# A self-attention and ternary FFN layer: the FFN weight quantised in the first phase, W in contiguous blocks, a last strip in halves

## The edit

The host lays W out in eight contiguous blocks of [128, 1024], each loaded by one plain transfer. The FFN weight is loaded once, in chunk 1, into the buffers that held W before its cast; its magnitudes are summed in chunk 2, the scale is made in chunk 3, and the eight blocks are made ternary in chunks 3 to 6, stored as bf16 to a scratch in HBM and loaded in one transfer when the energies are done. The transposed normalised rows get a second buffer. In chunk 0 the statistics of the next rows are queued later, behind projections 5 to 7. In the first attention strip `mfin_col` and `sub` move later. The last strip takes its statistics per half, and applies, transposes, multiplies and stores in halves; `final(1)` moves behind its transposes.

```diff
--- before.py
+++ after.py
@@ -86,10 +86,11 @@
                    detect_race_conditions=False)
     x_d = nc.dram_tensor("x", [S, D], F32, kind="ExternalInput").ap()
-    wt_d = nc.dram_tensor("wt", [D, D], F32, kind="ExternalInput").ap()
+    wt_d = nc.dram_tensor("wt", [NH, P, D], F32, kind="ExternalInput").ap()
     b_d = nc.dram_tensor("b", [D], F32, kind="ExternalInput").ap()
     ft_d = nc.dram_tensor("ft", [D, D], F32, kind="ExternalInput").ap()
     out_d = nc.dram_tensor("out", [S, D], F32, kind="ExternalOutput").ap()
+    wq_d = nc.dram_tensor("wqscr", [D, D], BF16, kind="Internal").ap()
     es_d = nc.dram_tensor("escr", [S, EPITCH], F32, kind="Internal").ap()
     with contextlib.ExitStack() as ctx:
@@ -127,7 +128,8 @@
         WT = at(R_WT, NH * D, BF16, "WT")
         cmax = at(R_CM, S, F32, "cmax")
         lnb = [at(R_LN + i * 2 * KiB, D, BF16, f"lnb{i}") for i in range(2)]
-        ln1T = at(R_LN + 4 * KiB, NH * 512, BF16, "ln1T")
+        ln1T = [at(R_PT0, NH * 512, BF16, "ln1Ta"),
+                at(R_LN + 4 * KiB, NH * 512, BF16, "ln1Tb")]
         NER = 4
         ering = [at(R_ER + i * 2 * KiB, 512, F32, f"er{i}")
                  for i in range(NER)]
@@ -135,6 +137,10 @@
         xb.append(at(R_LN + 12 * KiB, D, F32, "xb3"))
         xe = [at(R_F + (16 + 4 * i) * KiB, D, F32, f"xe{i}")
               for i in range(4)]
+        absj = at(R_F + 12 * 2 * KiB, D, BF16, "absj")
+        wqb_strip = [14, 15] + [12 + 2 * c for c in range(2, NH)]
+        wqb = [at(R_F + wqb_strip[c] * 2 * KiB, D, BF16, f"wqb{c}")
+               for c in range(NH)]
         p31 = at(R_F + 28 * 2 * KiB, S, BF16, "p31")
         wqT = at(R_FT + 16 * KiB, NH * D, BF16, "wqT")
@@ -148,6 +154,7 @@
         outb = at(R_FT + 56 * KiB, D, F32, "outb")
         ln2 = at(R_FT + 60 * KiB, D, BF16, "ln2")
         ln2T = at(R_FT + 62 * KiB, D, BF16, "ln2T")
+        ln2T0 = at(R_FT + 32 * KiB, D, BF16, "ln2T0")
         out1 = [at(R_ER + i * 4 * KiB, D, F32, f"o1{i}") for i in range(2)]
         acc = at(R_XB + 4 * KiB, 16 * P, F32, "acc")
@@ -195,6 +202,7 @@
         sl_col = [Slot(mksem(f"dc{i}")) for i in range(3)]
         sl_res = [Slot(mksem(f"ds{i}")) for i in range(2)]
         sl_o = Slot(mksem("do"))
+        sl_o2 = [Slot(mksem(f"dp{i}")) for i in range(2)]
         POOL.op(lambda e, w: e.iota(
@@ -306,7 +314,8 @@
                 scale=-0.5))
         def ln_stats(s):
-            rstd_tok[s] = ln_rstd(s % 2, ln_moments(xbuf(s), s % 2, x_tok[s]))
+            t = ln_moments(xbuf(s), s % 2, x_tok[s])
+            rstd_tok[s] = ln_rstd(s % 2, t)
         def ln_apply(s):
             k = s % 2
@@ -321,12 +330,12 @@
         def xtrans(s, q=None):
             k, pos = s % 2, s % 4
-            dst = ln1T.rearrange("p (c x) -> p c x", c=NH)[
+            dst = ln1T[s // 4 % 2].rearrange("p (c x) -> p c x", c=NH)[
                 :, :, pos * P:(pos + 1) * P]
             srcs = [lnb[k][:, j * P:(j + 1) * P] for j in range(NH)]
             xtr_tok[s], ln1T_tok[s] = tpack(
                 srcs, [apply_tok[s]], q or ACT, dst, True,
-                [fproj_pe.get(s // 4 - 1)])
+                [fproj_pe.get(s // 4 - 2)])
         cast_tok = {}
@@ -335,8 +344,7 @@
         def w_load(h):
             sl_w[h].tok = SP.dma(sl_w[h], lambda e, w: e.dma_start(
-                wst[h].rearrange("p (c x) -> p c x", c=NH),
-                wt_d[:, h * P:(h + 1) * P].rearrange("(c p) x -> p c x", p=P)))
+                wst[h][:, :], wt_d[h]))
         def w_cast(h):
             cast_tok[h] = POOL.op(lambda e, w: e.tensor_copy(
@@ -350,7 +358,7 @@
                 for dc in range(NH):
                     inst = e.matmul(
                         bk[:, :], WT[:, h * D + dc * P:h * D + (dc + 1) * P],
-                        ln1T[:, dc * 512:(dc + 1) * 512],
+                        ln1T[c % 2][:, dc * 512:(dc + 1) * 512],
                         start=(dc == 0), stop=(dc == NH - 1))
                 return inst
             tp = PE.op(pe, fbank_free[h % 2], cast_tok[h],
@@ -366,6 +374,13 @@
         ftr_pe = {}
         def ftrans(s, *waits):
+            waits = list(waits)
+            if s == 12:
+                waits.append(ab_tok[NH - 1])
+            if s >= 16:
+                waits.append(q_tok[(s - 16) // 2])
+            if s in wqb_strip:
+                waits.append(wqst_tok[wqb_strip.index(s)])
             srcs = [fT[:, h * S + s * P:h * S + (s + 1) * P]
                     for h in range(NH)]
             ftr_pe[s], f_tok[s] = tpack(srcs, [fT_tok[(s // 4, NH - 1)]], ACT,
@@ -710,22 +725,60 @@
                 out_d[I * P:(I + 1) * P, :], outb[:, :]), fin_tok[(I, 1)])
-        def ft_load(i, c, free):
-            return SP.dma(sl_x[i], lambda e, w: e.dma_start(
-                xb[i][:, :], ft_d[c * P:(c + 1) * P, :]), free)
-
+        def ln2_stats0(nb):
+            src = out1[0][:, nb * 512:(nb + 1) * 512]
+            DVE.op(lambda e, w: e.bn_stats(col(BST + 6 * nb, 6), src))
+
+        def tail():
+            t = ln_rstd(0, DVE.op(lambda e, w: e.bn_aggr(
+                col(MV, 2), col(BST, 12))))
+            at_ = []
+            for nb in range(2):
+                cs = slice(nb * 512, nb * 512 + 512)
+                at_.append(DVE.op(lambda e, w, cs=cs: e.tensor_scalar(
+                    ln2[:, cs], out1[0][:, cs], col(MV), col(RSTD),
+                    ALU.subtract, ALU.mult), t, ln2T_pe[1]))
+            ev = []
+            for nb in range(2):
+                srcs = [ln2[:, j * P:(j + 1) * P]
+                        for j in range(4 * nb, 4 * nb + 4)]
+                _, t = tpack(srcs, [at_[nb]], DVE if nb else ACT,
+                             ln2T0[:, nb * 512:(nb + 1) * 512], False, [])
+                ev.append(t)
+            final(1)
+            for nb in range(2):
+                def pe(e, w, nb=nb):
+                    inst = None
+                    for c in range(NH):
+                        w(ev[c // 4])
+                        inst = e.matmul(
+                            bank[4 + nb][:, :], ln2T0[:, c * P:(c + 1) * P],
+                            wqT[:, c * D + nb * 512:c * D + (nb + 1) * 512],
+                            start=(c == 0), stop=(c == NH - 1))
+                    return inst
+                tp = PE.op(pe, mb_free[0], mc_free[0])
+                cs = slice(nb * 512, nb * 512 + 512)
+                t = DVE.op(lambda e, w, cs=cs, nb=nb: e.scalar_tensor_tensor(
+                    xres[1][:, cs], bank[4 + nb][:, :], col(SCALE),
+                    out1[0][:, cs], ALU.mult, ALU.add), tp)
+                SP.dma(sl_o2[nb], lambda e, w, cs=cs: e.dma_start(
+                    out_d[0:P, cs], xres[1][:, cs]), t)
+
+
+
+        ft_tok = {}
         ab_tok = {}
-        ft_tok = {}
-
-        def absum_load(c):
-            free = ab_tok.get(c - 3) or apply_tok[NST - 4 + c % 3]
-            ft_tok[c] = ft_load(c % 3, c, free)
+        q_tok = {}
+        wqst_tok = {}
+
+        def ft_load(c):
+            ft_tok[c] = SP.dma(sl_w[c], lambda e, w: e.dma_start(
+                wst[c][:, :], ft_d[c * P:(c + 1) * P, :]), cast_tok[c])
         def absum(c):
-            i = c % 3
             ab_tok[c] = ACT.op(lambda e, w: e.activation(
-                xb[i][:, :], xb[i][:, :], AF.Abs, bias=col(ZERO), scale=1.0,
-                accum_out=col(ABS8 + c)), ft_tok[c])
+                absj[:, :], wst[c][:, :], AF.Abs, bias=col(ZERO), scale=1.0,
+                accum_out=col(ABS8 + c)), ft_tok[c], apply_tok[7])
         def scale_prep():
             DVE.op(lambda e, w: e.reduce_sum(col(TOT), col(ABS8, 8), AXX),
@@ -733,35 +786,35 @@
             t = DVE.op(lambda e, w: e.tensor_scalar(
                 tmp[:, :], idf[:, :], 0.0, col(TOT), ALU.mult, ALU.add))
             tp = PE.op(lambda e, w: e.matmul(
-                MB[:, 0:2], tmp[:, :], col(ONE2, 2), start=True, stop=True),
-                t, fbank_free[0])
+                bank[4][:, 0:2], tmp[:, :], col(ONE2, 2), start=True,
+                stop=True), t, fbank_free[0])
             tmp_free[0] = tp
-            mb_free[0] = DVE.op(lambda e, w: e.tensor_scalar(
-                col(SCALE), MB[:, 0:1], 1.0 / (D * D), EPS, ALU.mult,
+            fbank_free[0] = DVE.op(lambda e, w: e.tensor_scalar(
+                col(SCALE), bank[4][:, 0:1], 1.0 / (D * D), EPS, ALU.mult,
                 ALU.max), tp)
             DVE.op(lambda e, w: e.tensor_scalar_mul(
                 col(HTH), col(SCALE), 0.5))
             return DVE.op(lambda e, w: e.tensor_scalar_mul(
                 col(NHTH), col(SCALE), -0.5))
-        q_tok = {}
-
-        def quant_load(c):
-            i = 2 * (c % 2)
-            free = q_tok.get(c - 2) or ab_tok[6 if i == 0 else 5]
-            ft_tok[8 + c] = ft_load(i, c, free)
-
         def quant(c):
-            i = 2 * (c % 2)
-            dst = wqT[:, c * D:(c + 1) * D]
+
+
+            dst = wqb[c]
             DVE.op(lambda e, w: e.tensor_scalar(
```

(109 more changed lines are left out.)

## The computation

```python
# per core: x is [4096, 1024] float32; W and weight are [1024, 1024]
def attn(x, W, b):
    f = einsum('sd,hd->sh', x, W) + b
    e = einsum('ih,jh->ij', f, f) + clip(abs(i - j), 0, 10) * 0.01
    return einsum('ij,jh->ih', softmax(e), f)

def ffn(x, weight):
    scale = maximum(mean(abs(weight)), 1e-5)
    w_ternary = clip(round(weight / scale), -1, 1)
    return einsum('si,oi->so', x, w_ternary * scale)

x = x + attn(layernorm(x), W, b)
x = x + ffn(layernorm(x), weight)
```

## The kernel as it stood

| | us |
|---|---|
| median of 3 runs (range) | 1062.34 (1061.44 to 1063.13) |
| the profiled execution: its time / span of its slowest core | 1061.85 / 1060.2 |
| TensorE matmul busy in that span | 1010.5 (95%) |
| VectorE busy | 567.8 (54%) |
| ScalarE busy | 468.5 (44%) |
| GpSimd busy | 158.6 (15%) |

### Profiler output for the unedited kernel

The page is one execution under the profiler, slowest core; times in us unless marked ns, Lnnn a source line. Parts: engine busy times, 40 slices in busy tenths (PEclk is TensorE's granted clock), DMA queues, the critical chain, the costliest instruction groups (busy, mean ns, idle before and its releaser), DMA issues.

```text
span 1060.2 us, 17455 instructions; the slowest of 8 cores (1051.5 to 1060.2 us)
## 1 busy us (share of the span) xinstructions
PE 1010.5 (95%) x5734; PEld 516.0 (49%) x5734; DVE 567.8 (54%) x925; ACT 468.5 (44%) x628; POOL 158.6 (15%) x160
## 2 busy tenths in 40 slices
PE   7799999999999979689999999999999999999996
PEld 6354554545454435345555555455554544545442
DVE  4445757667868467364334344344444555555532
ACT  3456655555454644534444434544334334332410
POOL 4000000000000000000101112113133242434430
PEclk9999999999999989889999999999999999999997
DMA  9523434343333643744435445356365564747210
GB/s 239 166 90 113 146 127 137 119 145 131 135 113 144 231 137 130 250 179 180 178 120 200 158 138 206 133 165 194 123 206 148 171 188 139 208 131 205 73 61 40
DMA packets 113466, 161.58 MB, mean 152 GB/s; under 512 B 5216, under 2 KB 80224, under 8 KB 111456
## 3 DMA queue, kind: packets, MB, share of 16 engines
q1 hardware_dynamic: 113344, 160.45, 46.3%
q0 software_dynamic: 32, 0.00, 0.0%
HBM read 109.06 MB, written 51.38 MB: 151 GB/s over the span
## 4 chain that ended last, share of the span: by engine, by line
PE 77%; DVE 12%; DMA 3%; ACT 3%; issue 2%; SPq 2%; DVEq 0%; ACTq 0%
PE pb L639 40%; PE pb L398 12%; PE pb L692 11%; PE pb L351 8%; PE pt L262 5%; DVE rm L423 4%; DVE cmax L427 4%; DMA xb<-ft 2%; SPq L337 2%; ACT er L415 1%; DVE lnb L313 1%; DMA xe<-x 1%; DVE st L295 1%; DVE st L296 1%; DVE wqT L760 1%
## 5 line engine op out<-in xcount | busy, mean ns | idle before, releaser
L398 PE MATMUL pb<-fT 128*128 128x512 bf16 (+3 forms) x1152 | 245.5, 369 | 0.6 <-ACT fT L361 0.6
L639 PE MATMUL pb<-f,pTa 128*128 128x512 bf16 x1024 | 237.4, 381 | 6.1 <-DVE o L651 6.1
L639 PE MATMUL pb<-f,pTb 128*128 128x512 bf16 x1024 | 237.4, 381 | 0.0
L398 PEld LDWEIGHTS pb<-fT 128*128 128x128 bf16 x1152 | 110.4, 100 | 114.9 <-issue 12.5
L639 PEld LDWEIGHTS pb<-f,pTa 128*128 128x128 bf16 x1024 | 98.4, 99 | 107.6 <-issue 8.1
L639 PEld LDWEIGHTS pb<-f,pTb 128*128 128x128 bf16 x1024 | 98.5, 99 | 101.6 <-issue 2.2
L651 DVE SCALAR_TENSOR_TENSOR o<-pb,st,xres 128x512 f32<-128x512 f32 x64 | 48.1, 751 | 155.3 <-PE pb L639 154.9
L351 PE MATMUL pb<-ln1T,WT 128*128 128x512 bf16 x512 | 115.7, 386 | 9.0 <-ACT fT L361 7.6
L692 PE MATMUL pb<-wqT,ln2T 128*128 128x512 bf16 x512 | 119.8, 388 | 4.1 <-DVE wqT L760 2.8
L415 ACT COPY er<-pb 128x512 f32<-128x512 f32 (+2 forms) x128 | 70.0, 547 | 81.2 <-PE pb L398 40.9
L423 DVE TENSOR_REDUCE rm<-er 128x1 f32<-128x512 f32 (+2 forms) x128 | 81.6, 637 | 20.7 <-ACT er L415 8.4
(11 more groups left out here) (84 smaller groups left out, 827.0 us busy)
## 6 DMA issues: line engine op xcount, KB each, us to landing
escr<-er SPq DMA_DIRECT2D x105, 256.0 KB, 2.3
xres<-x SPq DMA_DIRECT2D x32, 512.0 KB, 5.0
out<-outb SPq DMA_DIRECT2D x32, 512.0 KB, 2.9
xb<-x SPq DMA_DIRECT2D x28, 512.0 KB, 4.1
xb<-ft SPq DMA_DIRECT2D x16, 512.0 KB, 4.7
wst<-wt SPq DMA_DIRECT2D x8, 512.0 KB, 8.8
escr<-eB SPq DMA_DIRECT2D x15, 256.0 KB, 2.7
eB<-escr SPq DMA_DIRECT2D x2, 1920.0 KB, 10.8
```

Source lines behind the costliest of these rows:

```text
L398: inst = e.matmul(bk[:, 0:n], fT[:, h * S + I * P:h * S + (I + 1) * P], fT[:, h * S + c0:h * S + c0 + n], start=(h == 0), stop=(h == NH - 1))
L639: inst = e.matmul(bank[nb][:, :], pT[I % 2][:, j * P:(j + 1) * P], f_sb[:, j * D + nb * 512:j * D + (nb + 1) * 512], start=(pos == 0), sto ...
```

## On the chip

Faster: a run takes 1.6% less time than it did.

The changed kernel takes 1046.61 us (median of four, 1044.65 to 1047.46), the kernel before 1062.74 us on the same chip: a ratio of 0.9843, 95% interval [0.9821, 0.9866], so 16 us faster where 31 were forecast. On the chip of the experiments with later statistics and with the ends alone, eight of ten and four of five executions ran with a lower granted clock on some pairs of cores (the medians of all are 1061.29 and 1063.91 us), so for those two only the executions and cores without it are read.

What follows compares the result with a forecast made beforehand. The prediction took TensorE, busy for 95% of the span, to bound the kernel. Its terms, -6 (start), -21 (border and last chunk), -7 (tail) and +3 (new waits), sum to -31 us: 1031 us, range 1019 to 1046.

Steps and rivals of the forecast that it cites:

- the last term of the sum: First phase: quantisation's longer pass, 1.29 us eight times on VectorE, with new scratch traffic, adds 3 us of new waits.
- this wait (5.7 us in the last chunk): Last chunk: TensorE's 5.7 us wait at the scale matmul goes, with the sum of magnitudes taken in chunk 2.
- Start: First projection: of TensorE's 7.6 us wait for evictions, later statistics and longer W loads win 6 us.
- Border and last chunk: Phase border and last chunk: 8.8 us idle, 5.7 us scale matmul wait and 7 us low clock, 21 us won.
- the low clock: Border window and before it: low clock cost up to 7 and 4 us more; 7 of these 11 counted as won.
- The second read's 16.80 us wait: Phase border: the FFN weight's second read took 16.80 us to come; first attention strip stands 6.1 us behind quantisation.
- Tail: After the last strips: halves and earlier statistics win 6 us of TensorE idle time, a shorter last store 1.
- the second buffer for transposed rows: Transposed normalised rows: a second buffer was counted as winning nothing.
- The extreme case named in the forecast: Chunks 2 to 6: queues stop, 4 us per quantised block; border wins fall to next late load; about 1066 us; slower: 0.04.

## Review

### Why the forecast was right in direction and wrong in size

The forecast was 1031 us, between 1019 and 1046; 1046.61 us were measured.

The main cause, outright: the change wins about 39 us and gives 25 of them back (14 us net on the median core, 16 in the time, which is that of the slowest). Chunk 7 and the first four attention strips became 26.1 us shorter, the start 4.5 and the tail 8.2; chunks 1 to 6 became 24.9 us longer. Making the weight ternary on VectorE inside the first phase causes 15 of those 25: with the same kernel but a plain cast on GpSimd in place of the comparisons, chunks 3 to 6 were 15 us shorter, chunks 4, 5 and 6 took 50.7, 57.9 and 63.9 us, as before the change (51.0, 57.6, 64.0), and the time was 1031.72 instead of 1046.61 us (on another chip, where the kernel before took 1065.38 instead of 1062.74 us).

The step that failed is the last term of the sum, which put 3 us of new waits on quantisation "on a VectorE that is already 65% busy"; chunks 1 to 6 grew by 24.9 us. A chunk is a projection, in which VectorE has little to do, and then the energies. Late in the energies VectorE has no gap: in the last 30.9 us of chunk 6 of the kernel before it is busy 26.0 us, in 41 operations that nearly all follow each other with about 0.1 us between them, and it ends the maxima of a chunk when the next projection has already begun. By windows (length, PE, PEld, DVE, ...), the energies of that chunk in two parts:

```profile
293.20:312.00 18.80, 18.80 (x107) 9.23 (x106) 11.43 (x19) 7.85 (x15) 0.00 (x0) 1.00 0.24 88
312.00:342.90 30.90, 30.90 (x185) 16.03 (x184) 26.02 (x41) 16.07 (x25) 0.00 (x0) 1.00 0.43 159
```

The 65% is an average over 100 us; the 35% that it leaves free is not free in that last part. A quantised block is two passes, 0.75 and 1.29 us. Five of the eight blocks stand in the energies, two in chunk 3, one in chunk 4 and two in chunk 5. At the end of these chunks VectorE was 5.0, 5.0 and 4.1 us late for the next projection before the change, and 7.2, 6.1 and 6.9 us after it. The other three blocks stand at the end of a projection, and behind them VectorE still stood idle for 4.8 us or more: there the slack was real. Chunk 6 has only such a block of its own, and lost 4.8 us all the same, by the lateness that came over from chunk 5.

In the next projection the lateness multiplied, in ways that the traces show. ScalarE's queue holds the logarithm of the next rows' statistics ahead of finished projections; it stood 4.50 us there at the start of chunk 6 (1.37 before), both projection banks filled up, and TensorE waited 3.5 us. The Trainium skill (Perfetto Trace Analysis, Tensor Engine Instruction) calls VectorE, ScalarE and GpSimd strictly first in, first out; the 4.50 us with finished work behind it agree. And with such waits the granted clock fell, on most cores, for a while to the lower of its two levels, 1.2 instead of 2.4 GHz: on core 4 chunks 3 to 6 ran at 0.95 to 0.97 instead of 1.00, which is at most 8.6 of their 23.7 us. The store queue stopped at each quantised block as well, and ScalarE's waits for stored energies rose from 6.1 to 13.4 us (1.7 with the casts); how much of the 15 us is due to that was not separated.

Queueing the statistics later in every chunk of the changed kernel cut the wait for evictions from 10.8 to 1.1 us and made chunks 4 to 6 some 5 us shorter (chunk 6 took 64.4 us, 64.0 before the change). But chunks 1 to 3 grew by some 7 us, with longer waits, among them 5.2 us at the scale matmul, and the time stayed at 1047.78 and 1048.61 us. So the order of ScalarE's queue is part of what the late chunks paid; later statistics in every chunk only moved the loss.

Of the other 10 us, chunk 3 has 7.8: with the comparisons gone it still took 50.7 us against 42.9. TensorE stands 3.4 us at the scale matmul (the small one that sums the magnitudes across partitions), which waits for VectorE ahead of work that is ready, and its clock fell after that (0.97 over the chunk, at most 1.5 us). The forecast counted this wait (5.7 us in the last chunk) as gone; it was moved. These two make about 5 of the 7.8 us; the rest is open, and none of it was tried. The 2 us of chunks 1 and 2, where the weight is loaded and its magnitudes summed, were not taken apart.

The other terms came nearer. Start: 6 forecast, 4.5 measured. The forecast took 7.6 us of waits for evictions to be all at the start; 3.9 us of them were there, and the other 3.7 us in chunks 4 to 6. Border and last chunk: 21 forecast, 26.1 measured. TensorE's idle time there fell by 14.5 us, as counted; its busy time fell by some 11 us (156.0 to 144.7), where only 7 were counted for the low clock. The second read's 16.80 us wait is gone; its heir, the load of the ternary weight, is off the path, as this tile's view of the changed kernel shows (the transfer is issued at 438.4, lands 17.8 us later, and is first used at 467.2):

```profile
L707 PE MATMUL pb<-wqT,ln2T x15: 379/379/379, 467.2 to 470.4; 128*128 128x512 bf16 x15
L814 SPq DMA_DIRECT2D wqT<-wqscr x1: 518/518/518, 438.4 to 438.4; - x1
...
DMA to landing us min/median/max: 17.8/17.8/17.8
```

Tail: 7 forecast, 8.2 measured. That the second buffer for transposed rows does nothing, as forecast, was not tested alone.

Which part of the change made the kernel faster? Mostly the ends. The move of the weight alone gave 1058.88 us, a ratio of 0.9940 [0.9921, 0.9958]; the two ends alone, on the kernel before, gave 1047.23 us (one execution; 1059.83 to 1064.30 us for the kernel before on that chip), about what the whole change gives. The two gains do not add up to that of the whole: chunks 1 to 6 lost 19.5 us with the move alone and 24.9 us with both. The extreme case named in the forecast, in which in-order queues cost 4 us per quantised block, named the right mechanism, ScalarE and the store queue stopped at the blocks; it cost some 15 us for eight blocks, and its second half, that the border's gain falls to the next late load, did not happen.

### What to carry to other kernels

Read the busy share of the engine that is to take the extra work in the very stretch where the work will stand, not over the stage: 65% on average can be an engine without a gap in part of it, and then work put there makes it late, and the delay is paid more than once if other queues stand behind it; the same passes at the end of a projection had idle time behind them. A wait that is moved is gone only if the engine that waited has slack at the new place. When a change has parts that act in different stages, sum the stages of both traces first; here they showed a gain of 39 us and a loss of 25 where the total showed 16.

### What the runs showed of the hardware

GpSimd's casts slowed VectorE where they met. In the run with the cast, seven casts on GpSimd overlap eight operations on VectorE, of which three took longer; first GpSimd, then those three:

```profile
149.66 8.61 POOL L805 CAST wqb<-wst 128x1024 bf16<-128x1024 f32 x7 [0.48 <-POOL wqb L805]
```

```profile
152.70 0.88 DVE L442 TENSOR_TENSOR cmax<-cmax,er 128x512 f32<-128x512 f32 x1
...
154.08 0.55 DVE L442 TENSOR_TENSOR cmax<-cmax,er 128x128 f32<-128x128 f32 x1
154.73 1.47 DVE L322 TENSOR_SCALAR lnb<-xb,st 128x1024 bf16<-128x1024 f32 x1
```

The same operations take 0.69, 0.29 and 0.81 us elsewhere; the row maxima and the statistics in the same stretch kept their times. The Trainium skill (SBUF — State Buffer, Who interferes with whom) has VectorE and GpSimd block each other on a shared port, for operations with two inputs in SBUF and for some with one; the three rows agree, and the cost here, about 1.1 us, was small beside the 15 us won by freeing VectorE.

Low clock was often the price of short waits too, and not always. In the 3.5 us wait in the projection of chunk 6 the granted clock of core 4 fell to half, the lower level (1.2 GHz), for 6.8 us; the whole projection took 19.9 us at 0.83 of the full clock:

```profile
292.90:312.80 19.90, 16.18 (x66) 6.82 (x65) 14.17 (x22) 8.17 (x15) 0.00 (x0) 0.83 0.15 57
302.30:309.10 6.80, 5.40 (x13) 2.08 (x15) 5.38 (x10) 2.91 (x6) 0.00 (x0) 0.50 0.00 0
```

Core 5 of the same execution waited 3.5 us at the same place, kept its full clock, and ended the projection in 17.1 us:

```profile
290.50:307.60 17.10, 13.60 (x67) 6.06 (x65) 14.07 (x22) 7.89 (x15) 0.00 (x0) 1.00 0.13 50
```

So the low clock cost 2.8 us there, not much less than the wait itself, and the same wait did not always bring it. In the kernel before the same projection, with 0.6 us of waiting, ran at 1.00 and took 14.3 us.
